# A two-layer attention model on one core: merged diagonal groups, one store of q and k, doubled split weights, and loads issued a stage ahead

## The chip, the core and the metric

The kernel runs on one core of a Trainium2 chip. The metric is the time on the device in microseconds, from the first to the last instruction of one execution; the median of three runs is given beside the profiled execution.

## The reference

The input x is 4 x 2048 x 256 in float32. Two layers, each with a layernorm (no scale or shift) in front:

```
xn = layernorm(x)
x = x + recurrence(xn) + moe_attention(xn)       # layer 0
xn = layernorm(x)
x = x + causal_attention(xn) + channel_mix(xn)   # layer 1
```

The recurrence is y[t] = a[t] y[t-1] + b[t] per channel, with a and b from two sigmoid gates. In layer 0's attention a router (softmax of the mean over the sequence of xn Wr + br) picks 4 of 16 heads of each batch element; q, k and v of those heads (64 wide) are multiplied by a gate, and attention over all 2048 positions is not causal:

```
scores = einsum('bksd,bktd->bkst', Qk, Kk) / sqrt(64)
out = einsum('bkst,bktd->bksd', softmax(scores), Vk) @ Wo + bo
```

Layer 1's attention has 16 heads of 16 and is causal:

```
scores = einsum('bhid,bhjd->bhij', Qh, Kh) / sqrt(16)
scores = scores * causal - 1e10 * (1 - causal)
vals = einsum('bhij,bhjd->bhid', softmax(scores), Vh) @ W_o + b_o
```

channel_mix is sigmoid(xr W_r) * (relu(xk W_k)^2 W_v), where xr and xk mix each row with the row before.

## The kernel before

`program` (from L1799) runs stages one behind another, each with its own block of five instruction streams that are ordered by semaphores; a stage's buffers are released when it ends. Positions are handled in blocks of BLOCK = 512; QB = 4 blocks make a sequence, S = 4 tiles of P = 128 make a block, KT = 16 tiles a sequence. The stages, with the time each takes in the trace: constants and `recurrence` (0 to 206 us), `route`, `project0` (to 402), `attend0` (to 1731), `between` (to 2190), `attend1` (to 3971), `close` (to 4063.5). `pipelined` (L48) unrolls a body over a few steps, with a prologue and an epilogue outside of the hardware loop; `straight` (L69) unrolls all. A body gets at(d), the step d ahead or behind of the current, and None outside.

Products of q and k in fp32r are kept precise by splitting a number x into hi, its rounding, and lo = x - hi: hi is written by ScalarE (ACT) as a copy, lo by VectorE (DVE) as a difference.

*project0* (L466) makes q, k and v of the four chosen heads for the 16 blocks (4 batch elements of 4 blocks). For each batch element SyncE (SP) loads the heads' weights into `stage` (6 DMAs a head, 24 in all: the function `weights` inside, L511 to L522); for the first all 24 are issued in front, for the others in blocks q = 1 and 2. At a block with q = 0, ACT rounds the three weight tiles to `w_hi` (L579) after the v products of the block before (`v_ready`), and DVE subtracts to `w_lo` (L602); PE waits for `w_lo_ready` before the block's first matmul (L500). There is one copy of `w_hi` and `w_lo`. In a block, ACT writes `hi` from PSUM with the bias for the four outputs o (L590), then DVE `lo` from the same PSUM and `hi` (L619); q and k leave as two tensors `qk_hi` and `qk_lo` (2 stores each), and v as one (L537), DVE having added its bias (L622).

*attend0* (L628) goes over 8 units (a pair of heads of a batch element) of 4 query blocks, 32 blocks in all. `load` brings hi and lo of q and k, and v (5 DMAs, 5 MB a unit; L730, L731) into one of two sides, four blocks ahead. In each block and for each of 16 key tiles x PE computes scores (4 matmuls for each of the 2 heads: hi*hi, hi*lo, lo*hi, and minus the row's maximum; L777), ACT the exp (L862), PE the values (L800). Two blocks ahead, "items" (L787) compute q_hi x k_hi chunks of 128x512, of which DVE takes the maximum (L911), in a ring of three slots. The sums of exps are added by GpSimd (POOL; L888, 20 adds a block) and DVE.

*between* (L987) loads its weights with 14 DMAs (L1053 to L1062), then o, y and x of each block, and makes layer 1's q, k, v and the channel mix; `base` (the sum of all but the attention) goes to DRAM.

*attend1* (L1398) has 16 units (4 heads of a batch element: G1 = 4). `GROUPS` lists (q, kt): for query block q the key tiles kt = 0 to 4q + 3, 40 in a unit. A group is 4 scores (one a head; L1567), 4 exps (L1617), 4 values (L1580). On the diagonal, kt = 4q + i needs only the columns from 128 i on: widths 512, 384, 256, 128, and POOL masks a 128x128 triangle for each head (L1652). Scores have 3 PSUM banks, exps a ring of 16 buffers. In each group PE also makes two "pairs" (items of two heads, L1539, with a mask matmul on the diagonal L1545), whose maxima DVE reads (L1670), some 44 pairs ahead of the group; they ring over two slots. The maxima of block q become a row that SP copies into the operand `qs` (4 DMAs, L1512); the first score of q waits for it (`row_in`). At a unit's start SP first issues the 13 DMAs of the next unit's q, k, v (`load`, calling `load_unit`, L1385 to L1395), once the unit before has finished its values, and then the row and output DMAs in order of groups (the body at L1502 on).

*close* (L1700) turns o, multiplies by W_o and adds `base`: SP loads W_o, then `oin` and `bin` (512 KB each) for each of 16 blocks three ahead; PE turns (L1749) and projects (L1757), DVE adds (L1784), and SP stores.

## Time and profile before

| | |
|---|---|
| median of 3 runs | 4070.66 us (4067.41 to 4073.5) |
| profiled execution | 4065.21 us |
| its span, first to last instruction | 4063.5 us |
| mean granted clock of TensorE | 0.921 of 2.4 GHz |
| PE busy | 3718.5 us, 92% of the span |
| DVE, ACT, POOL busy | 2932.3 (72%), 2279.0 (56%), 1501.6 us (37%) |
| DMA | 314.66 MB, mean 77 GB/s |

Busy shares are an average over stages that have different limits; where the time goes is read at the stages and at their borders. In the rows below a bracket or the part behind the last bar gives the engine's idle time in front of an instruction or group, and what ended it. A granted clock of 1.00 is 2.4 GHz, one of 0.50 is 1.2 GHz.

### The profile page before, as it was taken

The numbers are of one execution on the slowest core, as the hardware profiler recorded it, in microseconds if no ns is written. First come the engines' busy times: TensorE is split into PE (matmuls) and PEld (weight loads), VectorE is DVE, ScalarE is ACT, GpSimd is POOL, SyncE is SP. The second block draws the span as 40 slices with busy tenths as digits, with TensorE's granted clock in tenths as the row PEclk, the third lists the DMA queues.
The fourth block names the chain that finished last, engine by engine and source line by source line (L and its number), as shares of the span: only waits on it lengthen the run. The fifth ranks groups of instructions, "written<-read, shape, count | busy, mean of one in ns | idle before, by whom it ended". The sixth has DMA issues, their size and how long they took to land. (4 is left out here: it accounts for less than half of the span.)

```text
span 4063.5 us, 78472 instructions
## 1 busy us (share of the span) xinstructions
PE 3718.5 (92%) x24368; PEld 2039.4 (50%) x24368; DVE 2932.3 (72%) x4028; ACT 2279.0 (56%) x4283; POOL 1501.6 (37%) x1862
## 2 busy tenths in 40 slices
PE   6758599999999999979996999999999999999997
PEld 3457255555555555457774444444444444444436
DVE  7745688888878788447775888887778787878832
ACT  7833154554545455534441677776667676767761
POOL 1100277777777777844441111111111111111110
PEclk9979699999999999979996899999999998989978
DMA  4348201101101010046665233333333333222107
GB/s 130 119 158 294 108 6 61 61 7 61 58 10 58 9 61 7 9 156 213 209 208 116 38 48 48 47 48 49 48 49 47 49 49 46 39 39 44 31 6 252
DMA packets 261024, 314.66 MB, mean 77 GB/s; under 512 B 65914, under 2 KB 209402, under 8 KB 248314
## 3 DMA queue, kind: packets, MB, share of 16 engines
q1 hardware_dynamic: 260602, 309.43, 29.5%
q8 instruction: 216, 3.54, 0.4%
q14 instruction: 206, 1.69, 0.2%
HBM read 166.11 MB, written 134.22 MB: 74 GB/s over the span
## 5 line engine op out<-in xcount | busy, mean ns | idle before, releaser
L1670 DVE TENSOR_REDUCE attend_part<-attend_item_ps 128x2 f32<-128x1024 f32 (+3 forms) x1280 | 1302.0, 1060 | 327.2 <-PE attend_item_ps L1539 231.2
L1617 ACT ACTIVATE attend_probs<-attend_score_ps 128x512 f32<-128x512 f32 (+3 forms) x2560 | 1195.0, 536 | 567.0 <-PE attend_score_ps L1567 550.8
L888 POOL TENSOR_TENSOR attend_sum_p<-attend_sum_p,attend_probs 128x512 f32<-128x512 f32 x640 | 886.5, 1413 | 234.2 <-ACT attend_probs L862 227.7
L862 ACT ACTIVATE attend_probs<-attend_score_ps,attend_scale_u 128x512 f32<-128x512 f32 x1024 | 625.2, 684 | 583.8 <-PE attend_score_ps L777 577.6
L1652 POOL TENSOR_SCALAR_AFFINE_SELECT attend_probs<-attend_probs 128x128 f32<-128x128 f32 x1024 | 290.2, 292 | 1479.4 <-ACT attend_probs L1617 1462.1
L911 DVE TENSOR_REDUCE attend_part<-attend_item_ps 128x1 f32<-128x512 f32 x1024 | 657.1, 685 | 123.8 <-PE attend_item_ps L787 119.0
L800 PE MATMUL attend_pv_ps<-attend_probs,attend_v 128*64 128x512 f32 x2048 | 469.0, 600 | 0.0
L1567 PE MATMUL attend_score_ps<-attend_qs,attend_ks 49*128 49x512 f32 (+3 forms) x1280 | 392.5, 479 | 15.2 <-ACT attend_probs L1617 13.9
L1567 PE MATMUL attend_score_ps<-first_qs,first_ks 49*128 49x512 f32 (+3 forms) x1280 | 382.7, 472 | 23.7 <-issue 16.4
L1567 PEld LDWEIGHTS attend_score_ps<-attend_qs,attend_ks 49*128 49x128 f32 x1280 | 185.3, 201 | 326.0 <-ACT attend_probs L1617 281.5
L1567 PEld LDWEIGHTS attend_score_ps<-first_qs,first_ks 49*128 49x128 f32 x1280 | 181.4, 199 | 317.5 <-ACT attend_probs L1617 279.2
L1580 PE MATMUL attend_pv_ps<-attend_probs,attend_v 128*32 128x512 f32 (+3 forms) x2560 | 330.9, 592 | 7.3 <-ACT attend_probs L1617 1.5
L1580 PE MATMUL attend_pv_ps<-attend_probs,first_v 128*32 128x512 f32 (+3 forms) x2560 | 324.3, 581 | 6.6 <-ACT attend_probs L1617 1.6
L787 PE MATMUL attend_item_ps<-attend_k_hi,attend_q_hi 64*128 64x512 f32 x1024 | 264.5, 481 | 55.7 <-DVE attend_part L911 28.6
L1539 PE MATMUL attend_item_ps<-first_ks,first_qs 48*128 48x512 f32 (+3 forms) x1280 | 265.4, 443 | 30.2 <-DVE attend_part L1670 21.5
L800 PEld LDWEIGHTS attend_pv_ps<-attend_probs,attend_v 128*64 128x64 f32 x2048 | 136.0, 137 | 252.9 <-issue 201.8
L1539 PE MATMUL attend_item_ps<-attend_ks,attend_qs 48*128 48x512 f32 (+3 forms) x1280 | 250.0, 416 | 11.4 <-DVE attend_part L1670 7.5
L777 PE MATMUL attend_score_ps<-attend_q_hi,attend_k_hi 64*128 64x512 f32 x1024 | 239.3, 446 | 6.5 <-ACT attend_probs L862 3.3
L777 PE MATMUL attend_score_ps<-attend_minus,attend_unit_row 64*128 64x512 f32 x1024 | 214.9, 401 | 0.0
L777 PE MATMUL attend_score_ps<-attend_q_hi,attend_k_lo 64*128 64x512 f32 x1024 | 213.9, 400 | 0.9 <-issue 0.9
L777 PE MATMUL attend_score_ps<-attend_q_lo,attend_k_hi 64*128 64x512 f32 x1024 | 213.1, 399 | 0.0
L787 PEld LDWEIGHTS attend_item_ps<-attend_k_hi,attend_q_hi 64*128 64x128 f32 x1024 | 120.9, 195 | 164.8 <-DVE attend_part L911 125.2
(213 smaller groups left out, 4808.7 us busy)
## 6 DMA issues: line engine op xcount, KB each, us to landing
qk_hi<-project_hi SPq DMA_DIRECT2D x32, 512.0 KB, 4.4
qk_lo<-project_lo SPq DMA_DIRECT2D x32, 512.0 KB, 5.6
attend_v<-v SPq DMA_DIRECT2D x16, 1024.0 KB, 19.2
parts<-between_hi SPq DMA_DIRECT2D x32, 512.0 KB, 3.6
parts<-between_lo SPq DMA_DIRECT2D x32, 512.0 KB, 4.0
v<-between_vs SPq DMA_DIRECT2D x64, 256.0 KB, 3.0
first_qs<-parts SPq DMA_DIRECT2D x48, 256.0 KB, 8.6
first_ks<-parts SPq DMA_DIRECT2D x48, 256.0 KB, 18.7
```

The costliest lines, as they stand in the source:

```text
L777: mm = e.matmul(score_ps[:, y % BANKS], lhs, rhs, start=(n == 0), stop=(n == 3))
L787: e.matmul(item_ps[:, slot], q_hi[rows, s.side, s.q * BLOCK + j * P:s.q * BLOCK + (j + 1) * P], k_hi[rows, s.side, kc * BLOCK:(kc + 1) * B ...
L800: mm = e.matmul(pv_ps[w * DH0:(w + 1) * DH0, :], v[:, s.side, x, w * DH0:(w + 1) * DH0], probs[:, x % RING, w], start=(x == 0), stop=(x == ...
L862: e.activation(probs[:, x % RING, w], score_ps[:, (x * W + w) % BANKS], ACT.Exp, scale=scale_u[:, s.side, w:w + 1]).then_inc(exp_done, 1)
L888: e.tensor_tensor(sum_p[:, s.slot, w], a, probs[:, x % RING, w], ALU.add).then_inc(added_p, 1)
L911: e.tensor_reduce(part[:, w, x // QB, x % QB:x % QB + 1], item_ps[:, slot], AX.X, ALU.max).then_inc(item_read, 1)
L1539: mm = e.matmul(bank[:, w, 0:width], qs[s.slot][rows, u_, tile:tile + P], ks[s.slot][rows, u_, kc * BLOCK:kc * BLOCK + width], start=True, ...
L1567: e.matmul(score_ps[:, x % BANKS, off:], ks[s.slot][rows, h // W, kt * P:(kt + 1) * P], qs[s.slot][rows, h // W, q * BLOCK + off:(q + 1) * ...
L1580: mm = e.matmul(pv_ps[h * HV:(h + 1) * HV, off:], v[s.slot][:, kt, h * HV:(h + 1) * HV], probs[:, (g * G1 + h) % RING, off:], start=(kt == ...
L1617: e.activation(probs[:, x % RING, off:], score_ps[:, x % BANKS, off:], ACT.Exp, scale=DH1 ** -0.5).then_inc(exp_done, 1)
L1652: e.affine_select(out=tile, in_=tile, compare_op=ALU.is_ge, fill=0.0, base=0, pattern=[[1, P]], channel_multiplier=-1).then_inc(masked, 1)
L1670: last = e.tensor_reduce(part[:, u_ * W:(u_ + 1) * W, j, kc], bank[:, :, 0:width], AX.X, ALU.max)
```

## The change

Five stages are touched.

1. project0: q and k are stored once, in float32, as `qk0`. ACT takes the outputs o = 0 and 2 from PSUM, DVE o = 1 and 3; there are 3 stores a block. `w_hi` and `w_lo` exist twice, and the split for the next batch element comes at the end of block q = 3. The first element's weights are issued by SP (heads 0, 1) and ACT (heads 2, 3). At block 8 SP issues the load of attend0's unit 0. All loops are unrolled.
2. attend0: a unit is loaded with 3 DMAs (3 MB), q and k raw into `q_lo` and `k_lo`; ACT rounds them to hi in 8 pieces of 128x512, three blocks ahead, and POOL subtracts in place, 8 pieces, one and two blocks ahead. Unit 0's 8 copies come at the stage's start. In block 29 of 32 SP issues `load_middle`.
3. between: its 14 weight DMAs, and x, o and y of its first two blocks, are those of `load_middle`.
4. attend1: on the diagonal, key tiles 4q + 1 (384 columns) and 4q + 3 (128) share a bank and an exp of 512 columns, then comes 4q + 2 (256): 36 groups a unit. The pairs are spread over groups by their width (`started`), in place of two to each. With the load of unit 1 SP issues `load_last`, W_o and all of base (17 DMAs, 8.65 MB).
5. close: W_o and `base` are in SBUF already.

```diff
 # project0
-        w_hi, w_lo = (sb(n, [P, 3, C, K0 * DH0], F32R) for n in ("w_hi", "w_lo"))
+        w_hi, w_lo = (sb(n, [P, 2, 3, C, K0 * DH0], F32R) for n in ("w_hi", "w_lo"))
...
+                    if s.t == 2 * QB:
+                        for slot in range(2):
+                            e.wait_ge(stored[slot], 16 * STORES * QB // 2)
+                        load_heads(e, 0, 0, k_first, q_first, v_first, qk0, v0, unit_in[0])
...
+            weights(e, 0, (0, 1))
+            straight(NBLK, body, ahead=1, behind=1)
...
+            def split(b):
+
+                e.wait_ge(staged, (b + 1) * 16 * LOADS)
+                wait(e, v_ready, (b - 1) * QB)
+                for n in range(3):
+                    e.activation(w_hi[:, b % 2, n], stage[:, n], ACT.Copy).then_inc(w_hi_ready, 1)
...
-                    for o in range(4):
-                        e.wait_ge(qk_ready, s.t * 4 + o + 1)
-                        e.activation(hi[:, s.slot, o], qk_ps[:, o], ACT.Identity, bias=bias[:, o:o + 1]).then_inc(hi_ready, 1)
+                    for o in (0, 2):
+                        e.wait_ge(product_ready, s.t * 4 + o + 1)
+                        e.activation(qk[:, s.slot, o], qk_ps[:, o], ACT.Identity, bias=bias[:, o:o + 1]).then_inc(even_ready, 1)
+                    if s.q == QB - 1 and s.b < B - 1:
+                        split(s.b + 1)
+            e.wait_ge(picks_in, 16)
+            weights(e, 0, (2, 3))
+            split(0)
+            straight(NBLK, body, ahead=1, behind=0)
...
 # attend0
+        PIECES = 2 * QB
+        PIECES_AT = {2: {2: (0, 0), 4: (0, 1), 6: (0, 2), 8: (0, 3), 10: (1, 0)}, 1: {2: (1, 1), 4: (1, 2), 6: (1, 3)}}
...
+                if at(0) is not None and isinstance(at(0).t, int) and at(0).t == n_blocks - 3:
+                    for slot in range(2):
+                        e.wait_ge(out_stored[slot], 16 * QB)
+                    load_middle(e)
...
+                    if ahead is not None and ahead.q == 0 and x % 2 == 0:
+                        if x == 0:
+                            e.wait_ge(unit_in[ahead.side], (ahead.uses + 1) * 16 * LOADS)
+                        hi, raw = ((k_hi, k_lo), (q_hi, q_lo))[x // 2 // QB]
+                        cols = slice(x // 2 % QB * BLOCK, (x // 2 % QB + 1) * BLOCK)
+                        e.activation(hi[ahead.side][:, cols], raw[ahead.side][:, cols].bitcast(F32), ACT.Copy).then_inc(rounded, 1)
...
+                        e.wait_ge(rounded, unit.b * PIECES + r * QB + n + 1)
+                        e.tensor_tensor(tile, tile.bitcast(F32), hi[unit.side][:, n * BLOCK:(n + 1) * BLOCK].bitcast(F32),
+                                        ALU.subtract).then_inc(rest, 1)
 # attend1
-    GROUPS = [(q, kt) for q in range(QB) for kt in range(S * (q + 1))]
+    Piece = namedtuple("Piece", "kt off pos width")
+    GROUPS = []
+    for q in range(QB):
+        GROUPS += [(q, [Piece(kt, 0, 0, BLOCK)]) for kt in range(S * q + 1)]
+        GROUPS += [(q, [Piece(S * q + 1, P, P, 3 * P), Piece(S * q + 3, 3 * P, 0, P)]), (q, [Piece(S * q + 2, 2 * P, 2 * P, 2 * P)])]
...
+    def load_of(n):
+        q, j, _, kc = PAIRS[n % NP]
+        return 1 + 7 * (S if kc < q else j + 1)
+
+    TOTAL = sum(load_of(n) for n in range(NP))
+
+    def started(g):
+        done, n = 0, LEAD
+        while done * NG < TOTAL * g:
+            done, n = done + load_of(n), n + 1
+        return n
...
-        for x in (2 * g + LEAD, 2 * g + 1 + LEAD):
+        for x in range(started(g), started(g + 1)):
...
                 if at(1) is not None and not (isinstance(at(1).t, int) and at(1).t == 0):
                     load(at(1))
+                    if isinstance(at(1).t, int) and at(1).t == 1:
+                        load_last(e)
 # close
+def load_last(e, last, base, W_o):
+
+    wo, tile, last_in = last
+    base_v = base.rearrange("(t s p) d -> t p s d", p=P, s=S)
+    e.dma_start(wo[:], W_o.rearrange("(c p) h -> p c h", p=P)).then_inc(last_in, 16)
+    for t in range(NBLK):
+        e.dma_start(tile[:, t], base_v[t]).then_inc(last_in, 16)
...
-                    wait(e, total_ready, s.t - 3)
-                    e.dma_start(bin_[:, s.place], at_step(base_v, s.t)).then_inc(block_in[s.place], 16)
```

How this moves instructions is shown at two places. The first is the queue of PE in attend1, at the diagonal of q = 2 of a unit (`attend_score_ps` are scores, `attend_item_ps` the items of a pair, `attend_pv_ps` the values), before:

```order
L1567 MATMUL attend_score_ps<-first_qs,first_ks 128x384
L1539 MATMUL attend_item_ps<-attend_ks,attend_qs 128x512 x2
L1545 MATMUL attend_item_ps<-program_later,program_pick 128x128 x4
L1539 MATMUL attend_item_ps<-attend_ks,attend_qs 128x512 x2
L1545 MATMUL attend_item_ps<-program_later,program_pick 128x128 x4
L1567 MATMUL attend_score_ps<-first_qs,first_ks 128x384 x2
L1580 MATMUL attend_pv_ps<-attend_probs,first_v 32x512 x4
L1567 MATMUL attend_score_ps<-first_qs,first_ks 128x384
L1567 MATMUL attend_score_ps<-first_qs,first_ks 128x256
```

The same place in the changed kernel:

```order
L1669 MATMUL attend_score_ps<-first_qs,first_ks 128x384
L1669 MATMUL attend_score_ps<-first_qs,first_ks 128x128
L1635 MATMUL attend_item_ps<-attend_ks,attend_qs 128x512 x2
L1641 MATMUL attend_item_ps<-program_later,program_pick 128x128 x4
L1635 MATMUL attend_item_ps<-attend_ks,attend_qs 128x512 x2
L1641 MATMUL attend_item_ps<-program_later,program_pick 128x128 x4
L1669 MATMUL attend_score_ps<-first_qs,first_ks 128x384 x2
L1669 MATMUL attend_score_ps<-first_qs,first_ks 128x128 x2
L1683 MATMUL attend_pv_ps<-attend_probs,first_v 32x512 x4
L1669 MATMUL attend_score_ps<-first_qs,first_ks 128x384
L1669 MATMUL attend_score_ps<-first_qs,first_ks 128x128
L1669 MATMUL attend_score_ps<-first_qs,first_ks 128x256
```

Each head's scores of 384 and of 128 columns now stand together in one group, and the group of 128 alone at the diagonal's end is gone. The second place is the queue of SP at the start of attend1 (unit 0: rows of q = 0 and 1, next unit's load, row of q = 2), before:

```order
L1512 DMA first_qs<-attend_row 1x4x128 x8
L1394 DMA attend_qs<-parts 16x2x2048 x6
L1394 DMA attend_ks<-parts 16x2x2048 x6
L1395 DMA attend_v<-v 128x2048
L1512 DMA first_qs<-attend_row 1x4x128 x4
```

And in the changed kernel:

```order
L1608 DMA first_qs<-attend_row 1x4x128 x8
L1460 DMA attend_qs<-parts 16x2x2048 x6
L1460 DMA attend_ks<-parts 16x2x2048 x6
L1461 DMA attend_v<-v 128x2048
L1806 DMA last_wo<-in_L_attn_W_o 128x2x256
L1808 DMA last_base<-base 128x4x256 x16
L1608 DMA first_qs<-attend_row 1x4x128 x4
```

The 17 DMAs of `load_last` stand in front of the row of q = 2; at the other units the order of load and row is as before.

## Rows read from the trace of the kernel before

**Rows 1.** Busy us (instructions) of PE, PEld, DVE, ACT, POOL by stage; granted clock, DMA share, GB/s

```profile
206.30:237.80 31.50, 0.27 (x4) 0.14 (x4) 4.06 (x16) 4.68 (x10) 0.00 (x0) 0.50 0.14 30
237.80:401.80 164.00, 144.20 (x768) 123.91 (x768) 90.22 (x113) 63.23 (x89) 0.00 (x0) 0.91 0.73 260
1731.20:1746.20 15.00, 0.01 (x1) 0.00 (x0) 0.48 (x3) 0.00 (x0) 1.84 (x2) 0.50 0.68 187
2239.00:3971.00 1732.00, 1653.05 (x12750) 725.03 (x12747) 1324.09 (x1551) 1218.02 (x2624) 290.16 (x1024) 0.91 0.28 42
3971.00:4063.50 92.50, 73.97 (x386) 63.53 (x384) 20.33 (x19) 16.37 (x16) 0.00 (x0) 0.91 0.84 277
```

**Rows 2.** Timeline, start of project0: first and last weight DMA of 24, first split

```profile
217.31 0.45 SPq L516 DMA_DIRECT2D project_stage<-in_L_ffn_Wq  x1
233.41 0.45 SPq L522 DMA_DIRECT2D project_stage_bias_v<-in_L_ffn_bv  x1
...
237.00 1.90 DVE L602 TENSOR_TENSOR project_w_lo<-project_stage,project_w_hi 128x512 fp32r<-128x512 f32 x3 [19.83 <-ACT project_w_hi L579]
```

**Rows 3.** Groups of project0 by form, 237.8 to 401.8: busy, mean ns, idle before

```profile
L500 PE MATMUL project_qk_ps<-project_x_hi,project_w_hi 128*128 128x512 f32 x128 | 54.6, 427 | 48.2 <-DVE project_w_lo L602 48.2
...
L590 ACT ACTIVATE project_hi<-project_qk_ps,project_bias 128x512 fp32r<-128x512 f32 x64 | 42.5, 688 | 56.3 <-PE project_qk_ps L502 31.0 <-DMA v<-project_vs 25.0
```

**Rows 4.** Timeline, start of attend0: SP's first load, PE's first item

```profile
410.33 0.34 SPq L730 DMA_DIRECT2D attend_q_hi<-qk_hi  x1
...
426.35 0.79 PE L787 MATMUL attend_item_ps<-attend_k_hi,attend_q_hi 64*128 64x512 f32 x2 [24.55 <-DMA attend_v<-v]
```

**Rows 5.** attend0 in steady state: one window, and POOL's costliest group

```profile
700.00:1100.00 400.00, 397.16 (x2508) 227.98 (x2506) 324.44 (x477) 206.24 (x338) 310.20 (x226) 0.99 0.10 34
...
L888 POOL TENSOR_TENSOR attend_sum_p<-attend_sum_p,attend_probs 128x512 f32<-128x512 f32 x640 | 886.5, 1413 | 234.2 <-ACT attend_probs L862 227.7 <-POOL attend_sum_p L888 0.6
```

**Rows 6.** Timeline of SP: the first DMA of between

```profile
1734.52 0.39 SPq L1053 DMA_DIRECT2D between_wo<-in_L_ffn_Wo  x1
```

**Rows 7.** Timeline of ACT, the four exps of a full group of attend1

```profile
2603.88 2.06 ACT L1617 ACTIVATE attend_probs<-attend_score_ps 128x512 f32<-128x512 f32 x4 [0.53 <-PE attend_score_ps L1567]
```

**Rows 8.** ACT's exps of attend1 by form, 2190 to 3900: busy, mean ns, idle before

```profile
L1617 ACT ACTIVATE attend_probs<-attend_score_ps 128x512 f32<-128x512 f32 x1739 | 919.5, 601 | 314.5 <-PE attend_score_ps L1567 301.4 <-PE attend_pv_ps L1580 9.1
...
L1617 ACT ACTIVATE attend_probs<-attend_score_ps 128x384 f32<-128x384 f32 x248 | 112.1, 493 | 77.9 <-PE attend_score_ps L1567 77.5
...
L1617 ACT ACTIVATE attend_probs<-attend_score_ps 128x128 f32<-128x128 f32 x248 | 62.1, 275 | 79.3 <-PE attend_score_ps L1567 78.1
```

**Rows 9.** DVE's reads of a pair of full items in attend1, 2190 to 3900

```profile
L1670 DVE TENSOR_REDUCE attend_part<-attend_item_ps 128x2 f32<-128x1024 f32 x896 | 1064.8, 1221 | 276.0 <-PE attend_item_ps L1539 231.2 <-PE attend_item_ps L1545 39.2
```

**Rows 10.** A border of units: last values, SP's rows q = 2, PE's first use, two windows

```profile
2879.52 0.42 PE L1580 MATMUL attend_pv_ps<-attend_probs,attend_v 128*32 128x128 f32 x8
...
2888.45 2.44 SPq L1512 DMA_DIRECT2D first_qs<-attend_row  x4
...
2912.35 0.79 PE L1567 MATMUL attend_score_ps<-first_qs,first_ks 49*128 49x512 f32 x1 [4.45 <-DMA first_qs<-attend_row]
...
2880.00:2912.00 32.00, 25.62 (x219) 11.40 (x219) 25.75 (x32) 20.42 (x49) 8.80 (x31) 0.96 0.97 141
2912.00:2923.00 11.00, 10.65 (x51) 4.65 (x51) 6.80 (x6) 6.51 (x12) 0.00 (x0) 0.51 0.01 1
```

**Rows 11.** Timeline of PE, last unit: previous unit's last values, first score of q = 2

```profile
3848.95 0.43 PE L1580 MATMUL attend_pv_ps<-attend_probs,first_v 128*32 128x128 f32 x8
...
3877.25 0.50 PE L1567 MATMUL attend_score_ps<-attend_qs,attend_ks 49*128 49x128 f32 x2
```

**Rows 12.** Unit 0: SP's rows of q = 2, PE's first score of q = 2

```profile
2252.81 2.46 SPq L1512 DMA_DIRECT2D first_qs<-attend_row  x4
...
2274.71 0.50 PE L1567 MATMUL attend_score_ps<-first_qs,first_ks 49*128 49x128 f32 x2
```

**Rows 13.** Timeline of PE: first block of close

```profile
3981.00 1.94 PE L1749 MATMUL close_turn_ps<-program_ident,close_oin 128*128 128x128 f32 x8 [9.97 <-DMA close_bin<-base]
```

More of the change, by code:

```diff
@@ L565, in body @@
                         mm = product(e, v_ps[:, j], [part[:, s.slot, c, j * P:(j + 1) * P] for part in (x_hi, x_lo)],
-                                     [part[:, 2, c] for part in (w_hi, w_lo)], c)
+                                     [part[:, s.b % 2, 2, c] for part in (w_hi, w_lo)], c)
                 mm.then_inc(v_ready, 1)
-            pipelined(e, NBLK, 4, body)
+            straight(NBLK, body, ahead=0, behind=0)
         @block.scalar
         def _(e):
+            def split(b):
[3 more added lines that the diff above has]
+                    e.activation(w_hi[:, b % 2, n], stage[:, n], ACT.Copy).then_inc(w_hi_ready, 1)
             def body(at):
                 nxt, cur = at(1), at(0)
-                if cur is not None and cur.q == 0:
-                    e.wait_ge(staged, (cur.b + 1) * 16 * LOADS)
-                    wait(e, v_ready, cur.t)
-                    for n in range(3):
-                        e.activation(w_hi[:, n], stage[:, n], ACT.Copy).then_inc(w_hi_ready, 1)
                 if nxt is not None:
@@ L623, in body, with load_heads, attend0 @@
                                     ALU.add).then_inc(vs_ready, 1)
-            pipelined(e, NBLK, 4, body)
-def attend0(nc, qk_hi, qk_lo, v0, gates, o0, ident, passed):
+                    if s.q == QB - 1 and s.b < B - 1:
+                        split(s.b + 1)
+            split(0)
+            straight(NBLK, body, ahead=1, behind=0)
+def load_heads(e, b, i, k_lo, q_lo, v, qk0, v0, arrived):
+    w = P // DH0
+    qk_v = qk0.rearrange("r (u w) d n -> u r (w d) n", w=w)
+    v0_v = v0.rearrange("b p t (k e) -> b k p t e", k=K0 // w)
+    for dst, r in ((k_lo, 1), (q_lo, 0)):
+        e.dma_start(dst[:].bitcast(F32), at_step(qk_v, b)[r]).then_inc(arrived, 16)
+    e.dma_start(v[:], at_step(at_step(v0_v, b // (K0 // w)), b % (K0 // w))).then_inc(arrived, 16)
+def attend0(nc, qk0, v0, gates, o0, ident, unit0, load_middle, passed):
     W = 2
@@ L1395, in load_unit, with attend1 @@
     e.dma_start(v[:], at_step(v1, t)).then_inc(arrived, 16)
-def attend1(nc, parts1, v1, o1, ident, pick, later, early, passed):
+def attend1(nc, parts1, v1, o1, ident, pick, later, early, load_last, passed):
     units = B * H1 // G1
@@ L1430, in attend1 @@
     PEAK_RIDE = [narrow(PAIR_END[q] + 3, MINUS_AT) for q in range(QB)]
[L1431 to L1434 removed]
+    TURN_RIDE = [0] * QB
+    taken = [n % NP for n in PEAK_RIDE]
+    for q in (QB - 1, *range(QB - 1)):
+        first = started(LAST[q] + 3)
+        while narrow(first, TURN_AT) % NP in taken:
             first += 1
[L1436 removed]
+        TURN_RIDE[q] = narrow(first, TURN_AT)
+        taken.append(TURN_RIDE[q] % NP)
+    assert sorted(TURN_RIDE) == TURN_RIDE and TURN_RIDE[-1] < TURN_RIDE[0] + NP
     RIDES = {n: [("peak", q, PEAK_RIDE[q] // NP) for q in range(QB) if PEAK_RIDE[q] % NP == n]
@@ L1819, in program @@
         constants(nc, ident[:], pick[:], later[:])
+        unit0, middle, first, last = (outer.enter_context(ExitStack()) for _ in range(4))
+        sb, _, sem = names(nc, unit0, "unit0")
         with nc.sbuf_tensor("program_xnT", [P, C, B * T], F32) as xnT:
```

365 lines of the change are left out of this document (194 added, 171 removed).

## The prediction

> **What bounds the kernel now.** I read the busy time by stage first, then the timeline at every place where TensorE stands still. The reader is to see that TensorE is the bound inside the stages and that the idle time lies at their borders. In project0 PE is busy 144.2 of 164.0 us, in attend1 1653 of 1732, in close 74.0 of 92.5; ahead of project0 it does nothing for 31.5 us, ahead of between for 15.0 [rows 1]. Ahead of project0 the queue of SyncE issues 24 weight DMAs in 16.1 us while the DMA engines are 14% busy, and the split follows [rows 1, 2]. Inside project0 PE waits 48.2 us for w_lo, 28.5 of them before the window's first matmul and so 19.7 at the three changes of batch [rows 3]. attend0 begins with 24.55 us without PE, for DMA v [rows 4]; afterwards PE is busy 397.2 of 400 us, with POOL at 310 and VectorE at 324 [rows 5]. SP starts the weights of between 3.3 us after the stage's start, and PE has them 11.7 us later [rows 1, 6]. In attend1 a full group takes 2.06 us of ACT and 0.53 of waiting for scores, 2.59 together [rows 7]; exps of 512, 384 and 128 columns take 601, 493 and 275 ns [rows 8], a VectorE read of a full pair 1221 ns [rows 9].
>
> The view that decides most here is that of a border of units [rows 10]. The next unit's load stands in front of the row DMA of q = 2 on SP; DMA is 97% busy for 32 us, PE waits 4.45 us for the row, and in the 11 us after that the granted clock is 0.51. The row is issued at 2888.45 and reaches PE 24 us later. From the start of the last values of one unit to the first score of q = 2 it is 32.8 us [rows 10]; in the last unit, which loads nothing, 28.3 [rows 11]. So the row DMA, not the groups, sets this point in units that load. Unit 0 has its first score of q = 2 at 2274.7, its row is issued at 2252.8 [rows 12]. close has 9.97 us before its first matmul, for base [rows 13].
>
> **The change, part by part,** against the profiled execution (4065.2; its span is 4063.5 and the median of the runs 4070.7, 0.13% more).
>
> *First weights of project0.* Two queues issue 12 DMAs each: 8 us less. But x_hi (about 1.1 us, two exps of 512 columns [rows 8]) and x_lo (about 1.2, as VectorE's read of 1024 columns [rows 9]) now come after the split and in front of the first matmul, and all three copies of w_hi precede x_hi (1.7 less the 0.6 of the first): 8.0 − 2.3 − 1.1 is 4.6, less half a microsecond for semaphores: **−4.1**. Lower end −8, upper end +3.4 (queue gains nothing, the steps still come after). The 14% of DMA against 0.67 us per issue say that the sequencer is what limits. The Trainium skill (DMA: Bandwidth & Descriptors, "Issuing engines are not separate DMA queues") says that a second issuer saves only the sequencer's time, usually small beside the transfer; by its usual case this term would be about +3, by the rows it is −4.1, since here issuing is the large part.
>
> *Changes of batch.* The split of the next batch runs while the old weights are in use, but VectorE does it behind v's evacuation, so PE waits 1.22 + 0.63 for the first w_lo and 0.4 of hand-over: 2.25 in place of 6.6, three times: −13.0. PE also stays warmer: the granted clock in project0 is 0.91 [rows 1], and of the cold part I take back 3.4 us. **−16.4**; ends −13.0 − 6.8 = −19.8 (all idle gone) and −9 (half of the gaps stay). Stores fall from 2.5 to 1.5 MB a block: ACT's 25.0 us of waits for them [rows 3] lie beside PE, so I cost that at nothing; if stores still hold a buffer, it is this cover that shows. The 3 MB for unit 0 go on SP's queue at block 8 behind a wait for batch 0's stores, which have left by then; queued behind are the stores of block 9, with a block of some 9 us in hand.
>
> *Start of attend0.* Loads (16 us from SP's first issue to PE [rows 4]) disappear. What stays is the block change, 8.5 us until SP's first issue, somewhat less for ACT (say 5.7), and eight copies of 128x512 in a row at about 0.6 (an exp of that size [rows 8]): 4.8. 24.55 becomes 10.5 to 11: **−13.9**. Ends: −10 and −19.
>
> *attend0, steady.* Per unit ACT gets 8 copies, spread over a block of some 39 us (32 blocks between 477 and 1731 us) in which it is half idle (206 of 400 [rows 5]), and POOL 8 subtractions, at most 5 in a block: 5 × 1.41 = 7.1 us, where it has 9 idle of 39. Cost **0**: ACT's copies fall while PE works on values, POOL's slack takes the others. If the cover fails: 64 copies × 0.6 = +38; 64 × 1.41 = +90. Loads halve, already hidden. The 20 DMAs for between go in the third last block, 20 × 0.4 = 8 us of SP; rows for the next block stand behind them, with most of a 39 us block in hand: 0, at worst +8 once.
>
> *between.* PE starts when the stage does: **−11.6**, ends −9 and −12. The rest is unchanged.
>
> *attend1.* The matmuls are the same; a diagonal loses one group. ACT saves 4 × (493 + 275 − 601) = 0.67 us and one wait of 0.53; a second mask (290.2 us for 1024 on POOL [rows 1], 0.28 each) is added. Between 0, if PE is the bound, and 1.2, I take 0.35 for each, nearer to the former because PE is 95% busy [rows 1]. For q = 2 and 3 that is 0.7 a unit: −11. For q = 0 and 1 it gains nothing in the 15 units with a load: the row DMA is late at 32 us either way, and where PE is earlier it waits longer. A longer wait can take the clock from 2.4 to 1.2 GHz for the 11 us behind it, where PE is bound by VectorE in part; I allow +4 over the stage. *Unit 0:* the 8.65 MB of load_last go in front of the row of q = 2. close moves 277 GB/s with DMA 84% busy [rows 1], so 330 when fully busy, and the load takes 26 us. The row, now issued at 2252.8 with some 7 us of transfers still in front of it (an estimate), would be there at 2286, and PE wants it at 2274.7: +11. The last unit, without a load, gains the whole and is cold throughout: −4. Stage: **0**, ends −25 and +32.
>
> *close.* base and W_o are there; the first oin lands about 3 us sooner than base did, and the waits for base between blocks (PE idle is 18.5 us in all, 9.97 of them the first [rows 1, 13]) lose about 2: **−5**, ends −2 and −9.
>
> Sum: −4.1 − 16.4 − 13.9 − 11.6 + 0 − 5 = **−51**, 4014 for the profiled execution, 4019 on the median.
>
> **Rivals.**
> *B, the stall grows.* At every border PE reaches q = 2 a microsecond sooner, waits 5.5 us instead of up to 4.5, and the clock falls where it held. The 11 us at 0.51 cost at most 5.5 us; VectorE limits a part of them, so I take 3.2, at some ten borders that are spared now: +32, 4051. For it: 0.51 right behind a wait of 4.45 us [rows 10]. Against: the stage's mean clock is 0.91 [rows 1], so a good part of the borders is cold already and can't get worse.
> *A, the row is not bound by the load.* Then q = 0 and 1 shrink from 32.8 us to the 28.3 of the last unit [rows 10, 11] less 0.7, 5.2 each, and the 0.7 to 1 us of clock behind them goes too: 15 × 6 = −90 and −51 make 3929. Against: the same SP order before and after.
> *C, slower: uneven pairs.* The items are now spread by width. Seven groups of a unit hold two full pairs and a narrow one; VectorE needs 1.22 × 2 + 0.42 = 2.86 against 2.59 of the group. If in each PE waits for a whole read, 112 × 1.22 = +137, 4156. It decides from 0.46 us each; 0.27 each, the bare excess, would be +30. Against: over a unit VectorE is 76% busy, so neighbours absorb it.
> *D, slower: POOL's subtractions in attend0.* They add 64 × 1.41 us to an engine that already slows beside VectorE; if VectorE's reads come late by as much, PE waits for item slots: +90, 4109. It decides from 0.8 us each. POOL is at 78% and VectorE at 81% [rows 5], so both run together most of the time; still PE hardly idles there. The Trainium skill (SBUF — State Buffer, "SBUF: two separate sides") says that GpSimd and a VectorE operation with two SBUF inputs take one port pair in turns, each for its whole instruction; by it each subtraction would also hold VectorE's adds for its 1.4 us. No row of this trace separates the two engines' waits for each other.
> *E, the copies show.* ACT's 64 copies delay the exps: +38, 4057.
> *The preloads do nothing*, because what waits next (o of the last block, the block change) is as late: −51 becomes −51 + 11.6 + 10: 4041, inside the range.
>
> **How the numbers follow.** Forecast 0.56, B 0.16, A 0.06, C 0.06, D 0.06, E 0.06, no gain from preloads 0.04. The range has to reach the forecast's own ends (attend1 −25, project0 and the starts −9: 3985, and a little below, as A's mechanism may hold in part: 3978) and B and E at the other end (4057, to 4062). A, C and D lie outside, 0.18. This kernel's measurement tells 0.2%, 8 us, from no change: below 4062.5 is faster. Faster: forecast, B, A, E and preloads with the most of their spread, 0.85; same 0.06; slower 0.09 (C and D, less the part of C that stays small).
>
> **What would show it.** Right: project0's first matmul near 233.7 and its last near 381; gaps of about 2 us at the changes of batch; attend0's first item near 392; the first PE of between some 3.5 us into the stage; attend1's length within a few us of before, with the row wait at each border and a row wait of about 11 us in unit 0; close about 87 us. Wrong: PE under 98% busy in attend0 (D, E); waits of PE on VectorE's reads in groups of three items (C); 28 us or less from a border to q = 2 (A); more borders with clock near 0.5 (B).

## The result, and the profile after

The changed kernel takes 4115.91 us (median of 4 runs, 4105.48 to 4134.01), the kernel before 4069.03 (4065.37 to 4073.5): a ratio of 1.0119, interval 1.008 to 1.0159. The change makes the kernel slower by 47 us, where I had forecast 51 faster. The profiled execution is the longest of the four (4134.01, span 4132.3), so the two traces differ by 69 us, not 47.

Busy time by stage, with the columns of [rows 1] (the gap ahead of project0, project0, the gap ahead of attend0, that ahead of between, attend1 behind its prologue, close):

```profile
212.70:235.20 22.50, 0.00 (x0) 0.00 (x0) 5.21 (x19) 4.44 (x10) 0.00 (x0) 0.50 0.20 41
235.20:391.90 156.70, 143.63 (x768) 123.43 (x768) 66.79 (x79) 41.45 (x55) 0.00 (x0) 0.93 0.55 195
391.90:400.80 8.90, 0.07 (x3) 0.07 (x2) 4.47 (x8) 4.27 (x8) 3.75 (x4) 0.65 0.19 74
1706.80:1710.20 3.40, 0.00 (x0) 0.02 (x1) 0.46 (x2) 0.00 (x0) 0.03 (x1) 0.50 0.26 77
2202.00:4048.60 1846.60, 1617.94 (x12750) 732.05 (x12750) 1325.94 (x1551) 1192.38 (x2368) 276.40 (x1024) 0.91 0.28 44
4048.60:4132.30 83.70, 71.58 (x384) 63.80 (x384) 20.34 (x19) 16.37 (x16) 0.00 (x0) 0.93 0.64 202
```

From PE's first and last matmul of each stage, after against before: the end of route 3.3 us later (the kernels of this study all end route 2.0 to 4.1 us later than the first trace, those with its stages untouched too, so this is no effect of the change), the gap behind it 5.9 shorter, project0 7.3 shorter, the gap ahead of attend0 15.7 shorter, attend0 1.2 longer, the gap ahead of between 11.6 shorter, close and its gap 8.8 shorter. That is 37 us gained when between ends, and attend1, 1778.5 us before, takes 1892.7: **+114.2**. Everything that made the kernel slower is in one stage. There unit 0 is 15.8 us longer, the 14 units behind it 7.0 us each, and the last unit 0.3. The profiled execution lies 18 us above the median of its kernel: by the medians (47 slower, with 37 and 9 gained elsewhere) the stage loses nearer to 93.

In that stage the same 12750 matmuls keep PE busy 1618 of 1847 us, against 1653 of 1732 [rows 1]. Its items waited for VectorE; these are the two groups of PE's items (xcount | busy, mean ns | idle before, releasers):

```profile
L1635 PE MATMUL attend_item_ps<-first_ks,first_qs 48*128 48x512 f32 (+3 forms) x1280 | 267.1, 439 | 85.4 <-DVE attend_part L1766 46.9 <-DVE attend_out L1779 25.8 <-DVE attend_peak L1755 6.5
L1635 PE MATMUL attend_item_ps<-attend_ks,attend_qs 48*128 48x512 f32 (+3 forms) x1280 | 261.3, 424 | 70.0 <-DVE attend_part L1766 35.5 <-DVE attend_out L1779 27.7 <-DVE attend_row L1770 6.4
```

The same two groups before, where attend_out ends none of the idle time:

```profile
L1539 PE MATMUL attend_item_ps<-first_ks,first_qs 48*128 48x512 f32 (+3 forms) x1280 | 265.4, 443 | 30.2 <-DVE attend_part L1670 21.5 <-DVE attend_peak L1659 6.2
L1539 PE MATMUL attend_item_ps<-attend_ks,attend_qs 48*128 48x512 f32 (+3 forms) x1280 | 250.0, 416 | 11.4 <-DVE attend_part L1670 7.5 <-ACT attend_u L1627 2.0
```

The timeline shows where. Group 34 of a unit has three pairs (widths 512, 384, 512):

```profile
2658.29 3.22 DVE L1766 TENSOR_REDUCE attend_part<-attend_item_ps 128x2 f32<-128x1024 f32 x3 [0.49 <-PE attend_item_ps L1635]
...
2659.57 0.50 PE L1635 MATMUL attend_item_ps<-first_ks,first_qs 48*128 48x512 f32 x2 [1.01 <-DVE attend_part L1766]
...
2660.34 1.09 ACT L1716 ACTIVATE attend_probs<-attend_score_ps 128x512 f32<-128x512 f32 x2 [1.26 <-PE attend_score_ps L1669]
```

The reader is to see a chain: PE stands 1.01 us in front of the third pair, because the slot of the first is not read yet; the scores of heads 1 and 2 stand behind that pair in PE's queue, so ACT waits 1.26 us for a score instead of the 0.53 of [rows 7]. Group 17 is worse. It has four pairs, and the first carries the "turn" of a finished block, for which VectorE also makes a reciprocal and two products:

```profile
2719.02 0.41 PE L1651 MATMUL attend_item_ps<-program_ident,attend_u 64*128 64x64 f32 x8
...
2720.34 0.49 DVE L1779 TENSOR_TENSOR attend_out<-attend_item_ps,attend_inv 128x128 f32<-128x128 f32 x2 [0.16 <-DVE attend_inv L1775]
...
2720.88 0.39 PE L1635 MATMUL attend_item_ps<-attend_ks,attend_qs 48*128 48x256 f32 x2 [1.21 <-DVE attend_out L1779]
...
2722.11 1.08 ACT L1716 ACTIVATE attend_probs<-attend_score_ps 128x512 f32<-128x512 f32 x2 [2.00 <-PE attend_score_ps L1669]
```

The period from the end of a group's values to the next's is 2.61 us for a full group, before and after. Its median over the units is 4.51 in front of group 17 (four pairs), 3.8 at 20, 3.72 at 23, 3.96 at 28, 3.77 at 34, 4.26 at 7: all of them groups with a third pair. Nine groups of a unit have three or four pairs (3, 7, 17, 20, 21, 23, 28, 29 and 34).

Second, the row of q = 2. Unit 0, SP in front of it, then unit 1 and two windows, its border and the stretch behind it (columns as in [rows 10]):

```profile
2197.53 43.09 SPq L1808 DMA_DIRECT2D last_base<-base  x16
2240.67 2.43 SPq L1608 DMA_DIRECT2D first_qs<-attend_row  x4
```

```profile
2247.56 0.79 PE L1669 MATMUL attend_score_ps<-first_qs,first_ks 49*128 49x512 f32 x1 [11.54 <-DMA first_qs<-attend_row]
...
2359.26 0.79 PE L1669 MATMUL attend_score_ps<-attend_qs,attend_ks 49*128 49x512 f32 x1 [4.76 <-DMA attend_qs<-attend_row]
```

```profile
2327.00:2359.20 32.20, 23.70 (x214) 11.49 (x211) 23.74 (x30) 19.20 (x40) 8.29 (x31) 0.97 0.97 140
2359.20:2371.00 11.80, 11.74 (x57) 5.36 (x59) 6.54 (x6) 6.41 (x12) 0.00 (x0) 0.51 0.01 2
```

PE waits for this row in 12 units of 16, for 1.2 to 4.8 us where it isn't unit 0; before, in two. Behind each of the 12 waits the next 11 us have a mean granted clock of 0.50 to 0.69: TensorE is at 1.2 GHz for most of them, or for all.

### The profile page after: what moved, and what is told of

The parts are those of the page before. It is cut to its first block and busy times, and to the rows that moved or that the text cites. A ratio compares the mean times of both kernels' runs of the same rounds, so it can differ in the third digit from the quotient of the medians.

```text
span 4132.3 us, 76917 instructions
## 1 busy us (share of the span) xinstructions
PE 3684.3 (89%) x24368; PEld 2048.8 (50%) x24368; DVE 2929.1 (71%) x3996; ACT 2262.8 (55%) x4059; POOL 1564.8 (38%) x1926
## 5 line engine op out<-in xcount | busy, mean ns | idle before, releaser
L1716 ACT ACTIVATE attend_probs<-attend_score_ps 128x512 f32<-128x512 f32 (+1 forms) x2304 | 1168.3, 576 | 706.7 <-PE attend_score_ps L1669 703.0
L1748 POOL TENSOR_SCALAR_AFFINE_SELECT attend_probs<-attend_probs 128x128 f32<-128x128 f32 x1024 | 276.4, 292 | 1607.3 <-ACT attend_probs L1716 1603.6
L1669 PE MATMUL attend_score_ps<-first_qs,first_ks 49*128 49x512 f32 (+3 forms) x1280 | 353.8, 452 | 48.7 <-DMA first_qs<-attend_row 30.5
L1669 PE MATMUL attend_score_ps<-attend_qs,attend_ks 49*128 49x512 f32 (+3 forms) x1280 | 369.7, 473 | 21.7 <-DMA attend_qs<-attend_row 11.7
L1635 PE MATMUL attend_item_ps<-attend_ks,attend_qs 48*128 48x512 f32 (+3 forms) x1280 | 261.3, 424 | 70.0 <-DVE attend_part L1766 35.5
L833 PE MATMUL attend_pv_ps<-attend_probs,unit_v 128*64 128x512 f32 x1024 | 234.0, 599 | 0.0
L833 PE MATMUL attend_pv_ps<-attend_probs,attend_v 128*64 128x512 f32 x1024 | 233.8, 598 | 0.0
L1635 PEld LDWEIGHTS attend_item_ps<-first_ks,first_qs 48*128 48x128 f32 x1280 | 144.9, 205 | 136.1 <-DVE attend_part L1766 79.6
L1635 PEld LDWEIGHTS attend_item_ps<-attend_ks,attend_qs 48*128 48x128 f32 x1280 | 145.4, 201 | 107.8 <-DVE attend_part L1766 57.5
```

The lines of the kernel that those rows point to most:

```text
L833: mm = e.matmul(pv_ps[w * DH0:(w + 1) * DH0, :], v[s.side][:, x, w * DH0:(w + 1) * DH0], probs[:, x % RING, w], start=(x == 0), stop=(x == ...
L1635: mm = e.matmul(bank[:, w, 0:width], qs[s.slot][rows, u_, tile:tile + P], ks[s.slot][rows, u_, kc * BLOCK:kc * BLOCK + width], start=True, ...
L1669: mm = e.matmul(score_ps[:, x % BANKS, pos:pos + width], ks[s.slot][rows, h // W, kt * P:(kt + 1) * P], qs[s.slot][rows, h // W, q * BLOCK ...
L1716: e.activation(probs[:, x % RING, columns_of(g)], score_ps[:, x % BANKS, columns_of(g)], ACT.Exp, scale=DH1 ** -0.5).then_inc(exp_done, 1)
L1748: e.affine_select(out=tile, in_=tile, compare_op=ALU.is_ge, fill=0.0, base=0, pattern=[[1, P]], channel_multiplier=-1).then_inc(masked, 1)
```

## The experiments

Theory 1, before the runs: a third pair in front of the scores, with two item slots, is what costs; beside it the row of q = 2. Theory 2: merging 384 with 128 columns, or VectorE's throughput, is what costs. All ratios are to the kernel before on the same chips.

**e1, the third pair behind the scores.**

```diff
-                    for s, t, n, rides in pairs_at(at, g):
+                    work = list(pairs_at(at, g))
+                    for s, t, n, rides in work[:2]:
                         pair(s, t, n, rides)
                     if cur is not None:
                         scores([(cur, g, h) for h in range(1, G1 - 1)])
+                    for s, t, n, rides in work[2:]:
+                        pair(s, t, n, rides)
```

> The changed kernel; in attend1 PE makes the third and fourth pair of a group behind the scores of heads 1 and 2, not in front of them. Theory 1: a third pair in front of these scores holds PE until VectorE has read the pair two before it, and ACT's exps with it, by 0.5 to 1.9 us in six groups of a unit behind the first score of q = 2 (6.9 us a unit in the changed kernel's trace): it takes back about 110 of the stage's time, so 4000 to 4030 us, against 4116. Theory 2: the merged group of 384 and 128 columns or VectorE's throughput is what is slow: it stays at 4095 to 4120.

Measured: 4095.68 us, ratio 1.0056 (1.0037 to 1.0076). Theory 1 as I had put it falls: a fifth of the 110 came back. The timeline at group 34 of a unit:

```profile
2543.15 3.22 DVE L1769 TENSOR_REDUCE attend_part<-attend_item_ps 128x2 f32<-128x1024 f32 x3 [0.48 <-PE attend_item_ps L1635]
...
2544.43 0.50 PE L1635 MATMUL attend_item_ps<-attend_ks,attend_qs 48*128 48x512 f32 x2 [0.42 <-POOL attend_probs L1751]
...
2546.39 1.45 ACT L1719 ACTIVATE attend_probs<-attend_score_ps 128x512 f32<-128x512 f32 x4 [1.31 <-PE attend_score_ps L1669]
```

ACT's gap is now behind the group instead of inside it: PE makes its third pair at 2544.43, when the first of VectorE's three reads (from 2543.15, 1.2 us) is over (the releaser named there, a mask on POOL, feeds no item; it only ended at about the same time), and the values and the next group's score follow. With PE in program order and two slots, a third pair delays whatever stands behind it; moving it changes only which instruction. The periods fall by about 0.25 each (3.77 to 3.53 at group 34). Theory 1 was refined: it is the third pair, wherever in the group. No run gave the ring of items a third slot, so that two slots are too few is read from this timeline and not tried.

**e2, attend1's groups and pairs as before, all else changed.** The edit puts back `GROUPS` with 40 entries and `(2 * g + LEAD, 2 * g + 1 + LEAD)`, keeping load_last.

> The changed kernel with attend1's groups and pairs as before (40 groups, two pairs in each; the load for the last stage stays where the change put it). Both theories: all of the loss is in attend1's order, and the rest of the change gives about 37 us up to the end of between and 9 in close, less 11 for the row of q = 2 in unit 0: 4025 to 4045. If the loss came from elsewhere in the stage (the early load, tiles in other places), it stays above 4090.

Measured: 4033.65 us, ratio 0.9913 (0.9888 to 0.9938); attend1 takes 1792.2 us, with the row wait in unit 0. As expected: the loss is in attend1's order, and the rest of the change is worth 35 us.

**e3, the kernel before with only attend1's new groups and pairs.**

> The kernel before with attend1 of the change (36 groups, pairs spread by width), without the load for the last stage. Both theories: attend1 is longer by 103 us (the changed kernel's 1893 less 11 in unit 0, against 1779): 4160 to 4180. If the new order costs only together with the rest of the change: about 4069.

Measured: 4152.79 us, ratio 1.0196 (1.0158 to 1.0233), attend1 1861.9 us, +83. Slower as expected, though by less than 103: that number came from the longest run of the changed kernel, 18 us above its median, and PE waits for the row of q = 2 in 8 units here, not 12. e2 and e3 agree that no interplay with the other parts is needed.

**e5, only the spreading of the pairs, in the 40 groups of before** (cut to its main line; the turns stay on the same pairs).

```diff
-        for x in (2 * g + LEAD, 2 * g + 1 + LEAD):
+        for x in range(started(g), started(g + 1)):
```

> The kernel before with its 40 groups; only the pairs are spread over the groups by width, as the change does (five groups of a unit get three or four pairs: 4, 6, 19, 23 and 31). Theory 1: the spreading is what costs, since with two item slots a third pair waits for VectorE's read of the first; 1.2 to 1.9 us in each of the groups 19, 23 and 31, which lie behind the first score of q = 2, so +55 to +80 in 16 units: 4125 to 4150. Theory 2: the merging of 384 and 128 columns is what costs: within 10 us of 4070.

Measured: 4179.5 us, ratio 1.0242 (1.0209 to 1.0275). The spreading alone, with nothing merged, costs 101 us, more than expected. Groups 19 (four pairs, one with a turn), 23 and 31 have 4.51, 3.0 and 3.96 us where before they have 2.6, 1.9 and 2.6: 4.4 us a unit, 70 in all. The remainder goes with the borders, though no run separates it: PE waits for the row of q = 2 in 6 units instead of 2, and the stage's mean granted clock is 0.88 against 0.90. The idle time of one of the two groups of items:

```profile
L1554 PE MATMUL attend_item_ps<-attend_ks,attend_qs 48*128 48x512 f32 (+3 forms) x1280 | 273.1, 433 | 39.8 <-DVE attend_out L1697 24.5 <-DVE attend_part L1684 12.1 <-DVE attend_row L1688 2.7
```

e3 and e5 differ by the merged groups alone, under the same rule for the pairs. The merged ones are some 19 us faster (1.0196 against 1.0242), though the two intervals overlap.

**e9, merged groups and never a third pair.** On top of e6 (below), the eight pairs of width 128 are left out of each unit (`if j > 0 or kc < q`), and with them a part of the row maxima; each of the 36 groups has two pairs.

> The changed kernel with the split load and the late load for the last stage (4031), and in attend1 the eight pairs of width 128 left out of each unit, so that all 36 groups have two pairs; part of the row maxima is left out with them. Theory 1: with no third pair the merged groups are cheap: the 8.5 us a unit that the groups 2, 6, 16, 19, 22, 27, 28 and 33 take above 2.6 to 2.9 go, a unit takes 95 to 97 us, 3880 to 3920 in all. Theory 2: VectorE's time or the merged groups are what is long: only the time of the reads left out goes, 8 x 0.42 = 3.4 us a unit or less, 3975 to 4031.

Measured: 3883.02 us, ratio 0.9543 (0.9522 to 0.9565), as theory 1 expects. Units take 94.3 to 100.6 us between the first and the last, and PE's items wait 51.8 us, a third of the 158.2 of e6:

```profile
L1639 PE MATMUL attend_item_ps<-first_ks,first_qs 48*128 48x512 f32 (+2 forms) x1152 | 237.1, 438 | 35.4 <-DVE attend_part L1771 22.7 <-DVE attend_peak L1760 6.6 <-DVE attend_out L1784 3.7
L1639 PE MATMUL attend_item_ps<-attend_ks,attend_qs 48*128 48x512 f32 (+2 forms) x1152 | 229.3, 425 | 16.4 <-DVE attend_part L1771 11.1 <-DVE attend_out L1784 3.9
```

Against e6 it is 147 us less. Some of that is the work left out: the reads are 54 us (16 x 8 x 0.42) if all of it showed, and PE is busy 45 us less in the stage. The other 90 to 100 are waits that the third pairs cause; PE's idle time in front of items alone falls by 106. Merging itself is not what is slow: e9 is 112 us below e7 (the old groups, below), and less the 45 to 54 us of work left out, with 7 added that e7 saves in project0, an estimate of what merged groups are worth where none has a third pair is 65 to 75 us.

**e4, e6: the row of q = 2 in the middle of the load.** e4 is the kernel before, e6 the changed kernel; in e6 load_last also goes behind.

```diff
-                    load(at(1))
+                    load(at(1), 0)
...
                                                 row[h * S:(h + 1) * S, q % 2].bitcast(F32)).then_inc(row_in[q % 2], 16)
+                                if q == 2 and at(1) is not None and not (isinstance(at(1).t, int) and at(1).t == 0):
+                                    load(at(1), 1)
```

(load's second argument picks the part: 0 is q's six DMAs, 1 is k's six and v.)

> The kernel before; of the next unit's load in attend1 SP issues q's part first, then the row of q = 2, and only then k's part and v. Theory: the row of q = 2 is bound by the load in front of it; the first score of q = 2 comes some 28 us behind the last values of the unit before, not 32 to 33, in 15 units, with fewer stretches at 1.2 GHz: 3980 to 4005. Rival: the row lands as late as before or the next unit's first pairs then wait for k and v: 4060 to 4090.

Measured: 4049.64 us, ratio 0.9947 (0.993 to 0.9964): 22 us, a third or less of what I expected. The first window is the border of unit 1, the second that of unit 4, each from the last values of the unit before to the first score of q = 2:

```profile
2353.30:2381.20 27.90, 25.61 (x220) 11.62 (x220) 25.12 (x32) 19.96 (x48) 8.08 (x29) 1.00 0.99 129
...
2658.00:2690.70 32.70, 31.60 (x220) 14.27 (x220) 25.37 (x32) 20.37 (x48) 8.04 (x29) 0.74 0.93 138
```

Unit 1 comes to the 28 us of [rows 11]. Unit 4 takes 32.7 with no wait for the row at all: its granted clock is 0.74. In the kernel before 12 of 15 borders are of this kind, with a mean clock of 0.72 to 0.86 up to q = 2 and no wait for the row; in e4 it is ten. Two different things give 32 to 34 us there, the row where the clock is high and the clock where it is not, and I had read only the first.

> The changed kernel; in attend1 the row of q = 2 goes out between q's part and k's part of the next unit's load, and the load for the last stage behind them. Theory: in the changed kernel the row holds PE by 11.5 us in unit 0 and by up to 4.8 us in others, and a stretch at 1.2 GHz follows (33 to 36 us from the first score of q = 2 to that of q = 3, against 30): 11 + 15 x 3 to 5 come back, 4045 to 4065. If the row is no bound here either: about 4105, the 11 us of unit 0 alone.

Measured: 4030.53 us, ratio 0.9903 (0.9865 to 0.9941), 85 us less than the changed kernel, more than expected. SP, then the border of unit 1:

```profile
2313.30 2.69 SPq L1462 DMA_DIRECT2D first_qs<-parts  x6
2321.89 2.43 SPq L1610 DMA_DIRECT2D attend_qs<-attend_row  x4
2324.36 2.84 SPq L1462 DMA_DIRECT2D first_ks<-parts  x6
```

```profile
2313.20:2340.30 27.10, 23.32 (x214) 11.34 (x210) 23.49 (x30) 18.86 (x39) 8.06 (x30) 1.00 1.01 122
```

PE waits for this row in no unit. From the start of the last values, 10 of 15 borders of the changed kernel reach q = 1 in 6.7 or 6.8 us (before: a median of 11.1), and all of those with a load ran into the row; that is why the same edit gives 85 us there and 22 in the kernel before. In the traces attend1 is 105.7 us shorter: 14.7 in unit 0, 5.3 in each of the next 14, and 16.5 in the last unit, where the granted clock behind q = 3 is 0.79 and not 0.50. Nothing in the edit touches the last unit, and every other trace has some 0.5 to 0.6 there, so these 16 us may be luck; one of the four runs of e6 took 4051.22.

**e7, all that held.** Old groups and pairs, the split load, load_last behind the row, and the load of attend0's unit 0 at block 12 of project0.

> The changed kernel with attend1's groups and pairs as before, the split load and the late load for the last stage, and in project0 the load of attend0's unit 0 at block 12, not 8. Theory: against the kernel with the old groups alone (4034) it gains 11 us in unit 0, 10 to 22 at the borders (as the split load gave 22 in the kernel before) and 6.7 at the third change of batch: 3990 to 4010. If these overlap: 4010 to 4030.

Measured: 3995.32 us, ratio 0.9798 (0.9769 to 0.9826): as expected, 2.0% faster than the kernel before and about 3% faster than the changed one. e6 and e7 also tell what the new groups and the spreading cost together once the row is out of the way: 1787.0 against 1761.2 us in attend1, 26 us (42 without the clock of e6's last unit). With the row in front it is 82 (4115.91 against 4033.65 in e2): the new order costs much more where the row is late. project0 takes 148.7 us, its three changes of batch 6.4 us together:

```profile
L502 PE MATMUL project_qk_ps<-project_x_hi,project_w_hi 128*128 128x512 f32 x128 | 53.8, 420 | 29.0 <-DVE project_x_lo L627 22.6 <-DVE project_w_lo L614 6.4
```

**e8, three early starts undone** (24 weight DMAs from SP alone; unit 0 of attend0 loaded at the stage's start; the weights of between at its start), on top of e2.

> The changed kernel with the old groups of attend1, and three early starts undone, each to be read at its place in the trace: all 24 first weights of project0 from SP's queue (first weight DMA to first matmul 19 to 22 us against 15.1), unit 0 of attend0 loaded at the stage's start (gap ahead of its first item 22 to 26 us against 8.9, and no long gap at the third change of batch: 2.1 against 8.8), the weights of between loaded at its start (gap 14 to 16 us against 3.4). If another wait was as late in any of them, its gap stays short. Sum: 25 to 35 us above 4034.

Measured: 4058.8 us, one run, 25 above e2 and at the low end of what I expected. PE's first matmul of project0, attend0 and between:

```profile
242.02 0.80 PE L502 MATMUL project_qk_ps<-project_x_hi,project_w_hi 128*128 128x512 f32 x1 [30.70 <-DVE project_x_lo L621]
...
413.46 0.80 PE L811 MATMUL attend_item_ps<-attend_k_hi,attend_q_hi 64*128 64x512 f32 x2 [21.66 <-ACT attend_q_hi L883]
...
1736.06 1.12 PE L1165 MATMUL between_turn_ps<-program_ident,middle_hi 128*128 128x128 f32 x4 [15.15 <-DMA middle_bias_v<-in_L_attn_b_v]
```

project0 itself takes 149.8 us, so without the 3 MB on SP's queue its third change of batch is short again (all three together 6.4 us). From the first weight DMA (219.26) to the first matmul it is 22.8 us, against 15.1 in the changed kernel: the second queue gives 7.7, and the new order of the first steps takes 2.3 (20.5 before). The early loads give 12.8 us at attend0 and 11.8 at between. By the Trainium skill (DMA: Bandwidth & Descriptors, "Issuing engines are not separate DMA queues") the second issuer would save little; here, with 24 small DMAs at 0.67 us of issuing each, the measurement decides for the row.

**e10, e11: more work for PE at the border.** On top of e7, every score narrower than 512 columns is made twice (e10), or first at 512 columns and then as it is (e11).

```diff
+                if off > 0:
+                    e.matmul(score_ps[:, x % BANKS, off:], ks[s.slot][rows, h // W, kt * P:(kt + 1) * P],
+                             qs[s.slot][rows, h // W, q * BLOCK + off:(q + 1) * BLOCK], start=True, stop=True)
```

> The kernel e7 (old groups, 3995); every score on a diagonal narrower than 512 columns is computed twice by PE into the same place. Theory: at a border of units the granted clock falls to 0.5 because PE does less there, and that costs 4.9 us (32.8 against 27.9 to the first score of q = 2) in 12 of 16 units; with more work on PE it stays at 1.0 in some or all: 3940 to 3990. Rival: the fall has another cause, or the added matmuls cost as much (48 of 0.05 to 0.16 us a unit, 5 us if all of it shows): 3995 to 4075.

> As e10, but the first of the two matmuls is 512 columns wide: 48 x 0.21 = 10 us more work for PE in a unit. Theory: the clock holds at more borders than in e10, but the narrow groups grow by 4 x 0.21 less what PE idles in them now (about 0.3): up to 6 us a unit lost, 4.9 gained where the border was at 0.5: 3980 to 4060. Rival (the clock does not depend on this work): 4050 to 4150.

Measured: e10 4022.63 us, ratio 0.988 (0.9864 to 0.9896); e11 4038.06 us (4009.78 to 4049.39), 0.9915 (0.989 to 0.9941). Both are slower than e7: e10 lies in the range of its rival, e11 inside that of the theory, but without a gain. Attend1's middle in e10, then in e7:

```profile
2300.00:3750.00 1450.00, 1390.70 (x11511) 668.57 (x11507) 1149.41 (x1344) 1027.16 (x2207) 250.00 (x873) 0.95 0.31 48
```

```profile
2300.00:3780.00 1480.00, 1422.08 (x11260) 631.15 (x11256) 1188.85 (x1395) 1060.95 (x2284) 251.96 (x884) 0.93 0.31 47
```

The granted clock rises a little, the added matmuls cost more than that. Border by border more is to be seen. In e7 the clock stays at 1.00 up to q = 2 at 3 of 15 borders, in e10 at 10. But those ten take 29.2 to 31.6 us, where e7 takes 28.3 at 1.00 and 33.0 to 33.7 at 0.72 to 0.77, and the other five take 34.9 to 36.1. So a border at full clock is worth some 5 us in the old groups, and neither edit gets it for less than it costs. What makes the clock fall at a border stays open.

## Why the prediction was wrong, point by point

**attend1, forecast 0, measured +114: the step that failed.** Three of its terms were wrong.

*The spreading of the pairs had no term of its own.* I named it as rival C and gave it 0.06, because over a unit VectorE is 76% busy and "neighbours absorb it". The kernel of before already spoke against that: PE issues items in program order into two slots, so VectorE can't read ahead in a quiet group, nor catch up behind. What counts is each group, not the unit's sum. C's place was right and its 137 us near the size (the periods above 2.6 to 2.9 come to some 8.5 us a unit); its list of groups was not. It counted seven, where nine hold a third pair, and it left out that the turns, with their extra work on VectorE, now meet one (53.5 us of idle time end with attend_out, none before). e5 shows the spreading alone at +101, e9 the merged groups without it at 147 us less.

*The row of q = 2 was taken as equally late either way.* That holds for the distance to q = 2 (31.8 to 34.9 us in units 1 to 14 of the changed kernel, 32.1 to 33.7 before, counted as in [rows 10]). But I let it hold for all borders, and at 12 of 15 it was the clock that set it. In the changed kernel most borders came to be at full clock up to q = 1, PE waited at the row in 11 units beside unit 0, and the clock fell behind it, over groups that carry more work: rival B, which I gave 0.16 at +32. e6 puts row, clock and unit 0 together at 85 us, of which unit 0 has about 15 and the clock of the last unit up to 16. This and the 101 of the spreading can't be added up: each was measured with the other in place.

*A merged diagonal's own gain of 0.35 us*, 11 us in all, has the right sign: e5 against e3 gives some 19, and the estimate at e9 is 65 to 75 where no third pair stands in the way.

*The row of unit 0* was right: +11 forecast, 11.54 waited. *The last unit* was to gain 4 us and gained nothing (+0.3).

**project0's body, forecast -16.4, measured -7.3.** The changes of batch take 2.12 us, as forecast (2.25), but the third took 8.82:

```profile
273.92 0.47 PE L502 MATMUL project_qk_ps<-project_x_hi,project_w_hi 128*128 128x512 f32 x1 [2.12 <-DVE project_w_lo L614]
...
355.91 0.77 PE L502 MATMUL project_qk_ps<-project_x_hi,project_w_hi 128*128 128x512 f32 x1 [8.82 <-DVE project_w_lo L614]
```

I had named only the stores of block 9 as queued behind the 3 MB for unit 0. The weights of the last batch stand there too, and SP's first weight DMA behind the load takes 5.86 us to issue, not 0.4:

```profile
326.27 5.86 SPq L513 DMA_DIRECT2D project_stage<-in_L_ffn_Wq  x1
```

With the load at block 12 (e7) the body is 148.7 us, -15.3.

**The terms that held, by mechanism.** First weights -5.9 (forecast -4.1; e8 gives its two parts, -7.7 and +2.3). Start of attend0 -15.7 (-13.9): the eight copies are the last thing PE waits for, as said. between -11.6 (-11.6). close -8.8 (-5), mis-sized: the first wait falls from 9.97 to 7.43 us, near the 3 allowed, but the six waits for base between blocks were 3.75, not 2, and PE's own work, for which I had no term, takes 2.4 less at a granted clock of 0.93 (0.91 before). attend0 in steady state +1.2 (0), with PE busy 396.5 of 400 us in the window of [rows 5], so the copies on ACT and the subtractions on POOL are hidden and rivals D and E fall; the port pair's turns that the Trainium skill describes (SBUF — State Buffer, "SBUF: two separate sides") seem to show in single instructions, but not in the stage: POOL's adds have a median of 1.28 us where VectorE only reads items beside them and 1.72 where it only adds, before and after alike. The preloads do something: e8 gives 12.8 and 11.8 us. Rival A (the row not bound by the load) falls at [rows 10] and at the 12 waits.

## What to carry to other kernels

Here a ring of two slots between engines that work in program order passed on every local peak; balancing work over steps by its mean width only did harm, as one step then held three items. Read the bound at each step, not over the unit. And where a stage's borders always take the same time, look at each of them for what ends last: here two causes of the same length, a DMA behind a load and a clock at half, hid each other, and an edit that removed the one exposed the other. A good part of a change can hide behind a bad one: the merged groups were a gain, and came out as a loss together with the spreading. A preload that is free for its own stage is not free for its queue: name all that is issued behind it.

## What the runs showed of the hardware that I had not expected

SP's issuing slows down when much is in flight: 16 DMAs of 512 KB took 43.09 us to issue, where most DMAs elsewhere take 0.3 to 0.6 us each, so a small row behind them is late twice, at issue and in transfer. The third of the 16 alone takes 17.43 us to issue, and from the seventh on each takes 1.3 to 1.9, while they land one every 1.5 us; that issuing waits for earlier transfers is read from this agreement. And making every narrow score twice raised the mean granted clock in attend1 only from 0.93 to 0.95.
